# A relational graph attention layer in periods of ten steps: logits, folds and maxima moved to other slots of the period

### What is the reference?

```python
h_all = jnp.einsum('nf,rof->rno', x, W).reshape(r, n, h, d)
h_src = h_all[edge_type, src]
h_dst = h_all[edge_type, dst]
scores = jnp.einsum('ehd,hd->eh', h_src, attn_src) + jnp.einsum('ehd,hd->eh', h_dst, attn_dst)
scores = jnp.where(scores > 0, scores, NEG_SLOPE * scores)
amax = jnp.maximum(jax.ops.segment_max(scores, dst, num_segments=n), 0.0)
w = jnp.exp(scores - amax[dst])
denom = jax.ops.segment_sum(w, dst, num_segments=n) + 1e-12
w = w / denom[dst]
msg = h_src * w[..., None]
out = jax.ops.segment_sum(msg, dst, num_segments=n)
# returned: layernorm(x + out.reshape(n, h * d))
```

### Which lines change?

The calls are put in other slots. On TensorE `logits` goes from slot 4 to 5 and `gather_ends` and `spread_open` from 5 and 6 to 7 and 8; `turn_weights` and `spread_rise` go from slot 8 to slot 0 of the next period, ahead of the first `sums`; `dst_scores` goes from the odd slots to 2, 4, 6, 8 and slot 0 of the next period, and the folds of a period from slots 6, 7, 8, 9 and 1 to 7, 9, 1, 2 and 3. On ScalarE the copies of scores go from slots 2 and 4 to 4 and 5, `keep_logits` from 4 to 6, `weights` from 7 to 9 and `rises` from 9 to 1. On VectorE `maxima`, `carries`, `slopes` with `crossing`, and `shifted` go from slots 4, 5, 6, 7 to 6, 7, 8, 9; the picks go one slot later; the load of the window registers goes from behind `shifted` to behind the first scan; and the first `message` of a period stands at the end of its slot, behind a merge and `dst_rows`.

```diff
--- before.py
+++ after.py
@@ -677,23 +677,25 @@
             for b in range(NB + 1):
                 for i in range(B):
                     if b < NB:
-                        if i == 4:
+                        if i == 5:
                             logits(b)
-                        if i == 5:
+                        if i == 7:
                             gather_ends(b)
-                        if i == 6:
+                        if i == 8:
                             spread_open(b)
-                        if i == 8:
-                            turn_weights(b)
-                            spread_rise(b)
                     if b >= 1:
+                        if i == 0:
+                            turn_weights(b - 1)
+                            spread_rise(b - 1)
                         sums((b - 1) * B + i)
-                    if b + 1 < NB and i % 2 == 1:
-                        dst_scores((b + 1) * PAIRS + i // 2)
-                    if 1 <= b < NB and i == 1:
-                        fold(b, 4)
-                    if b + 1 < NB and i >= 6:
-                        fold(b + 1, i - 6)
+                    if 1 <= b < NB and i == 0:
+                        dst_scores(b * PAIRS + PAIRS - 1)
+                    if b + 1 < NB and i in (2, 4, 6, 8):
+                        dst_scores((b + 1) * PAIRS + i // 2 - 1)
+                    if 1 <= b < NB and i in (1, 2, 3):
+                        fold(b, i + 1)
+                    if b + 1 < NB and i in (7, 9):
+                        fold(b + 1, (i - 7) // 2)
 
 
         @block.scalar
@@ -807,16 +809,17 @@
             for b in range(NB + 1):
                 for i in range(B):
                     if b < NB:
-                        if i == 2:
+                        if i == 4:
                             scores_of(b, 0, 6)
-                        if i == 4:
+                        if i == 5:
                             scores_of(b, 6, B)
+                        if i == 6:
                             keep_logits(b)
-                        if i == 7:
+                        if i == 9:
                             weights(b)
-                        if i == 9:
-                            rises(b)
                     if b >= 1:
+                        if i == 1:
+                            rises(b - 1)
                         s = (b - 1) * B + i + AHEAD
                         if s + 1 < STEPS:
                             distances(s + 1)
@@ -1102,6 +1105,7 @@
                 dve.wait_ge(msk_in[b % 2], 16 * (b // 2 + 1))
                 dve.wait_ge(z_mm, b + 1)
                 v.tensor_tensor_scan(fwd[:, :], mask(b, 0), zT, 0.0, ALU.mult, ALU.max).then_inc(fwd_made, 1)
+                windows_of(b)
                 if b >= 1:
                     dve.wait_ge(open_made, 2 * b)
                     v.tensor_copy(opn[:, b % 2, 0, 1:2], opn[:, (b + 1) % 2, 0, 11:12]).then_inc(open_kept, 1)
@@ -1255,29 +1259,30 @@
             measured = {(NB, 3): 0, (NB, 5): 1, (NB, 8): 2}
             for b in range(NB + 1):
                 for i in range(B):
-                    if b >= 1:
+                    if b >= 1 and i:
                         message((b - 1) * B + i)
                     if b < NB:
-                        if i == 4:
+                        if i == 6:
                             maxima(b)
-                        if i == 5:
+                        if i == 7:
                             carries(b)
-                        if i == 6:
+                        if i == 8:
                             slopes(b)
                             crossing(b)
-                        if i == 7:
+                        if i == 9:
                             shifted(b)
-                            windows_of(b)
                     if b >= 2 and i == 0:
                         merge((b - 1) * B - 1)
                     if b >= 1 and i >= 1:
                         merge((b - 1) * B + i - 1)
-                    if 1 <= b < NB and i == 0:
+                    if 1 <= b < NB and i == 1:
                         pick(b * PAIRS + PAIRS - 1)
                     if b + 1 < NB:
+                        if i in (3, 5, 7, 9):
+                            pick((b + 1) * PAIRS + (i - 3) // 2)
                         dst_rows((b + 1) * B + i)
-                        if i % 2 == 0 and i >= 2:
-                            pick((b + 1) * PAIRS + i // 2 - 1)
+                    if b >= 1 and i == 0:
+                        message((b - 1) * B)
                     if (b, i) in inverted:
                         inverse(inverted[b, i])
                     if (b, i) in measured:
```

### What does the profiler show before the change?

How to read it: one execution, slowest core, us unless ns; L and a number is a source line. 1 busy time by engine, 2 the same in 40 slices (tenths; PEclk the granted TensorE clock), 3 DMA queues, 4 the chain that set the end, 5 groups by cost and what they waited for, 6 DMA issues and landing times.

```text
span 767.0 us, 13108 instructions
## 1 busy us (share of the span) xinstructions
PE 605.3 (79%) x2918; PEld 420.4 (55%) x2918; DVE 503.7 (66%) x1447; ACT 346.8 (45%) x1148; POOL 409.1 (53%) x425
## 2 busy tenths in 40 slices
PE   4999999998347978788987887877788978787640
PEld 4788888887124545455654555554455655455430
DVE  4532311110256887888787888787878888888887
ACT  2444444444304454456454456454455444456302
POOL 0100000000577777777777777777777777773343
PEclk9999999999557998999889999999989899999785
DMA  9555394444576676676666676667676666751004
GB/s 280 164 200 211 153 300 181 168 180 180 131 185 172 166 189 190 184 191 183 162 186 186 183 195 176 166 186 191 176 201 155 183 188 187 182 148 27 0 0 167
DMA packets 76871, 131.42 MB, mean 171 GB/s; under 512 B 44163, under 2 KB 52904, under 8 KB 73571
## 3 DMA queue, kind: packets, MB, share of 16 engines
q1 hardware_dynamic: 53860, 71.87, 28.9%
q0 software_dynamic: 19168, 55.52, 28.5%
q10 hardware_dynamic: 3766, 3.20, 1.3%
HBM read 97.44 MB, written 33.11 MB: 170 GB/s over the span
## 4 chain that ended last, share of the span: by engine, by line
PE 57%; DVE 26%; issue 7%; DVEq 4%; POOL 2%; DMA 2%; ACT 1%; SPq 0%; ACTq 0%; POOLq 0%
PE psH L666 19%; PE psH L531 19%; PE psX L618 6%; PE psE L628 5%; DVE M L1167 5%; DVE ohT L1085 3%; POOL G L464 2%; PE psE L521 2%; DVE msd L1095 2%; DVE ml L1109 2%; DVE fwd L1104 2%; DVE accW L1186 2%; PE psE L634 2%; DVE mx L1152 2%; DMA Wnat<-in_W 1%
## 5 line engine op out<-in xcount | busy, mean ns | idle before, releaser
L464 POOL DMA_INDIRECT G<-table,idx x392 | 377.6, 963 | 283.2 <-DMA sdst_d<-sdo 164.0
L666 PE MATMUL psH<-M,onehot 128*128 128x264 f32 x880 | 269.6, 435 | 53.5 <-DVE M L1167 48.5
L666 PEld LDWEIGHTS psH<-M,onehot 128*128 128x128 f32 x880 | 171.7, 210 | 109.1 <-issue 44.8
L752 ACT ACTIVATE apart<-iota_f,negslot 128x128 f32<-128x128 f32 x440 | 151.8, 392 | 10.1 <-DMA sdst_d<-sdo 5.6
L1167 DVE TENSOR_TENSOR M<-G,psH 128x528 f32<-128x528 f32 x220 | 152.8, 695 | 0.7 <-PE psH L657 0.7
L531 PE MATMUL psH<-WTh,xT 128*128 128x512 f32 x400 | 137.3, 405 | 0.0
L1186 DVE TENSOR_TENSOR accW<-psH,accW 128x264 f32 x220 | 94.8, 431 | 55.1 <-PE psH L666 33.2
L618 PE MATMUL psX<-ohT,sdw 128*64 128x256 bf16 x660 | 82.1, 311 | 40.7 <-DVE ohT L1085 25.2
L726 ACT COPY hbuf<-psH 128x512 f32<-128x512 f32 x100 | 58.8, 588 | 88.7 <-PE psH L531 88.7
L618 PEld LDWEIGHTS psX<-ohT,sdw 128*64 128x64 bf16 x660 | 40.1, 118 | 91.6 <-issue 55.1
L760 ACT ACTIVATE onehot<-apart 128x256 f32<-128x256 f32 x220 | 88.2, 401 | 3.2 <-PE psH L666 3.0
(11 more groups left out here) (161 smaller groups left out, 453.9 us busy)
## 6 DMA issues: line engine op xcount, KB each, us to landing
table<-hbuf SPq DMA_DIRECT2D x24, 1088.0 KB, 4.1
drow<-dst_d SPq DMA_DIRECT2D x22, 640.0 KB, 6.3
sdw<-sdst_d SPq DMA_DIRECT2D x220, 48.0 KB
typ<-typ_d SPq DMA_DIRECT2D x44, 160.0 KB, 6.3
G<-table,idx POOLq DMA_INDIRECT x392
msk<-mask_d SPq DMA_DIRECT2D x22, 160.0 KB
xres<-in_x ACTq DMA_DIRECT2D x6, 512.0 KB, 10.0
out<-xres SPq DMA_DIRECT2D x4, 640.0 KB
```

The costliest lines, as they stand in the source:

```text
L464: nc.gpsimd.indirect_dma_start(G[:, g % RING, t, :], None, table, bass.IndirectOffsetOnAxis(ap=idx[:, g, t:t + 1], axis=0)).then_inc(gath[ ...
L666: mm = nc.tensor.matmul(psP[s % 2][:, 0:ROW], onehot[:, s % HOTS, t, :], M[:, s % MSGS, t, :], start=t == 0, stop=t == T - 1)
L752: a_ = nc.scalar.activation(apart[:, s % 2, t, :], iota_f[:, :], ACT.Abs, bias=negslot[:, s, t:t + 1])
```

### How long did it take before?

| | before |
|---|---|
| time, median of 3 runs | 769.53 us (765.12 to 769.54) |
| profiled execution: its time, its span | 768.63 us, 767.0 us |
| TensorE matmuls busy | 605.3 us (79%) |
| VectorE busy | 503.7 us (66%) |
| GpSimd busy | 409.1 us (53%) |
| ScalarE busy | 346.8 us (45%) |
| mean granted clock of TensorE | 0.901 |
| 446 to 492 us: TensorE, VectorE, ScalarE, GpSimd busy | 36.52, 37.97, 23.52, 34.91 us |

### What happened to the run time?

The kernel now needs 1.3% less time.

| | before | after |
|---|---|---|
| time, median | 768.03 us (765.12 to 769.54) | 757.96 us (756.77 to 759.13) |
| ratio to before, 95% interval | | 0.9871 (0.985 to 0.9892) |
| span of the profiled execution | 767.0 us | 757.5 us |
| TensorE matmuls, VectorE busy | 605.3, 503.7 us | 576.7, 506.2 us |
| mean granted clock of TensorE | 0.901 | 0.923 |

The change made the kernel 10.1 us faster. In the profiled executions 8.3 of the 9.5 us are there when the last first scan starts, 1.2 come behind it.

What follows compares the result with a forecast made beforehand. The TensorE/VectorE loop was taken to bind before, the gathers after. An earlier last scan (7.8 us) and two messages (2.5), less an exposed turn (about 1), gave 9 us: from 769.5 to 760.5 us, within 755 to 768.

Steps and rivals of the forecast that it cites:

- The loop, not the gathers, binds the kernel before: Period stage: TensorE and VectorE take 22.85 us a period, the gathers 22.3 us, so the loop falls slowly behind.
- The gathers bind the kernel after: Period stage: the changed loop gets below 22.3 us a period, and GpSimd's row gathers then set the pace.
- only the lag is paid out: End of the periods: gathers get no faster; the last first scan starts near 697.5 instead of 705.3 us, 7.8 us earlier.
- two more messages done by the last scan: Behind the last first scan: two more VectorE messages are already done by then, saving some 2.5 us.
- the exposed turn of the weights: Behind the last first scan: the turn of the weights, no longer covered, gives back about 1 us.
- Up to 2.5 us a period: Loop of TensorE and VectorE: what shorter scan and merge waits and the moved register load together free.
- the scan's wait: VectorE's wait for the logits, 25.3 us or 1.2 us a period; issuing them a slot before the maxima removes most.
- the register load: VectorE: window registers load beside a scan and not behind dif, where the load shows as 0.44 us.
- merges waiting for TensorE: VectorE's merges wait 26.8 us; moving three folds out of the slots where TensorE sets the pace should remove part.
- The price: Period boundary: weights and their turn stand between dif and the next first message, about 1.1 us, mostly under other VectorE work.
- The strongest way to the other side: First message and TensorE wait some 2 us a period for weights, clock falls, loop above 23.3 us: 779 us; slower 0.13.

### Why was the prediction right, and where its sizes were off?

Main cause. Two paces lie close together in the period stage: a loop of TensorE and VectorE, 22.85 us a period before, and the issue of row gathers on GpSimd, 17.8 a period at 1.25 us each, 22.3 us, or 22.5 us by the 495 us that all 392 took. The change frees the loop by about 2 us a period, and from then on the gathers set the time, 22.45 us a period. The number that shows it: with half of the later gathers left out, the kernel after takes 722.6 us and not 758.0, and the kernel before still 767.3. So 44.6 us were freed, and 10.1 show in the kernel's time. Some 36 of the 44.6 us are the new order of the calls: with gathers thinned out, a period in which TensorE's mean granted clock is 1.00 (full clock) takes 22.24 us before and 20.53 after. Some 7 us more go with the clock, which was lower in 14 of the 20 periods behind the first of the one and in 3 of the other; why it was is open. Between 3 and 4 us lie behind the last first scan.

1. *The loop, not the gathers, binds the kernel before.* Right: leaving out half of the later gathers gave a ratio of 0.9989 (0.9968 to 1.001). But by the trace the loop was slower than the gathers only for its clock: its 4 periods at full clock took 22.3 us, the 16 at 0.85 to 0.93, mostly 22.7 to 23.7 us, made the mean of 22.85. The prediction took the 22.85 us as fixed and counted the clock only as a danger.
2. *The gathers bind the kernel after.* Right: 35.3 us of it go when they are thinned out. In its trace the logits wait for copied scores (39.7 us in 18 periods), the copies for landed groups (66.2 us), and GpSimd hardly for VectorE (0.9 us).
3. *The gathers don't get faster, and only the lag is paid out: the last first scan at about 697.5 us.* Right: 697.0 us, against 705.3. The last gather is issued at 691.4 us (before 692.1) and landed at 695.0; the forecast had it in place near 696. The pace of 22.3 us was a little low, as not every gather keeps to 1.25 us (22.5 us by the whole stage), but the forecast went by the end of the last gather and not by that pace.
4. *The rest: two more messages done by the last scan save 2.5 us, the exposed turn of the weights costs 1, together 1.5 us.* The sum was close, 1.2 us from the last scan to the end. The two terms were not measured apart. A third one was missing: behind the last scan three VectorE operations are stretched beside GpSimd's work, in the kernel after by 6.2 us in all and before by 5.0.
5. *Up to 2.5 us a period: 1.2 for the scan's wait, 0.44 for the register load, part of 26.8 us of merges waiting for TensorE.* The total is near what was found, 22.80 - 20.76 = 2.04 us a period with the gathers thinned out, but the terms under it were not.
   - The register load was mis-sized. The row showed 0.44 us of loading, but VectorE stood idle for 0.75 us around it. With half of the later gathers left out, putting it back cost 0.85 us in a period at full clock and 26.7 us in all. It was also worth more than a small share of the result: moved alone in the kernel before it gave 761.5 us, 6 of the 10 us.
   - The scan's wait, 25.3 us, held one of 6.5 us in the first period and about 0.9 us in each later one. With the gathers thinned out it is nearly gone in the kernel after (6.6 us in three times up to 660 us, before 23.3). Putting only the logits back into the maxima's slot cost 0.55 us in a period at full clock and 17.6 us in all, though the scan then waited 0.22 us a period.
   - The merges' wait hardly went: 26.8 us before, 22.7 after, 0.2 us a period.
   - Three things did not stand in the sum. TensorE's wait for `ohT`, which VectorE makes behind the register load, was 20.9 us before and is gone after; the load moved alone took it from 18.7 to 4.2 us (up to 660 us). TensorE's wait for `abS`, which follows the scans, fell from 23.5 to 1.4 us; with the gathers thinned out, putting the logits back raised it from 1.8 to 13.4 us. And the clock is worth about 0.3 of the 2.04 us a period.

   The load and the logits make 1.4 of the 1.71 us a period that were freed at full clock. The other moves were not tried by themselves.
6. *The price: the first message behind the weights' turn, mostly covered.* Right. VectorE waited 0.4 us in all for turned weights between 226 and 700 us. TensorE idles 1.05 us in nearly every period for that first message; in the kernel before it idled 1.07 us at about the same place, for `ohT`.
7. *The strongest way to the other side: that wait grows, the clock falls, the loop stays above 23.3 us.* It did not come in the kernel after: the clock went the other way, 0.923 against 0.901. With the register load put back and gathers thinned out, TensorE waited 1.89 us there, and in one period the clock of the 2.6 us from 459.29 us on was 0.54, four matmuls taking 1.98 us instead of 1.13. But the same wait stands in the 9 periods of that execution at full clock, so that it brings the fall is not shown.

The forecast of 760.5 us was 2.5 us above the measured 758.0. Of that, 1.5 us is the base: it started from 769.5, and the kernel before measured beside the new one gave 768.0.

### What carries over to other kernels?

Before pricing what a change frees, divide the stage by each engine's own pace, also of an engine that shows 53% busy: 392 gathers at 0.95 + 0.30 us, 1.27 us on average, made a floor of 22.5 us a period, 0.3 to 0.4 us under the measured one, and that distance over 21 periods, 7 to 8 us, and not the freed work, was most of the gain. Split the measured pace by the granted clock too: here the loop at full clock already stood at the floor. To see what a schedule change is worth behind such a floor, thin out the limiting work and time both kernels; here that turned 10 us into 45, and said that the next step is fewer or cheaper gathers and not better slots. A register load in an engine's order costs the idle time around it and what waits behind it, 0.75 us of idle VectorE here, so it belongs right behind a long instruction that is already released: moving one line gave 0.8% by itself.

### What did the runs show of the hardware?

Small VectorE operations stretch while GpSimd runs elementwise work. At the end of the kernel after, an operation on 8 x 1 elements takes 2.65 us instead of 0.14. The timelines of GpSimd and VectorE in the same stretch:

```profile
702.18 2.34 POOL L477 TENSOR_TENSOR accW<-accW,rden 128x1280 f32<-128x1280 f32 x1 [1.91 <-DVE rden L1199]
704.61 2.66 POOL L481 TENSOR_TENSOR xres<-accW,xres 128x1280 f32<-128x1280 f32 x1
```

```profile
702.59 0.21 DVE L1126 TENSOR_TENSOR_SCAN opn<-lcomb,opn,psE 8x10 f32<-8x10 f32 x1
...
702.80 1.80 DVE L1130 TENSOR_SCALAR ohB<-iota,slotF 8x128 f32<-8x128 f32 x1
704.53 0.16 DVE L1132 TENSOR_TENSOR LR<-opn,links 8x20 f32<-8x20 f32 x1
704.62 2.65 DVE L1133 TENSOR_TENSOR rise<-opn 8x1 f32<-8x1 f32 x1
```

The ends at 704.60 and 707.27 us are those of GpSimd's two instructions, 704.52 and 707.27; the scan, which reads one input from PSUM, ran beside the first of them in 0.21 us. The Trainium skill, "SBUF — State Buffer", section "SBUF: two separate sides", describes an exclusive lock of a shared port pair between GpSimd and VectorE operations with two SBUF inputs or in a two-port mode, held for a whole instruction. The trace agrees for these lines, and the size of the VectorE operation plays no part in the price. The kernel before had the same stretching there on other operations (`ml` 1.67, `mf` 2.22, `mx` 2.76 us, whose medians are 0.69, 0.47 and 0.48; 5.0 us over them). In the kernel after it is `ml` 2.80, `ohB` 1.80 and `rise` 2.65 us, 6.2 us over their medians. Whether the 1.2 us more reach the end of the kernel no run shows.
